# A wide-and-deep recommender kernel whose input tiles are scaled, turned and summed in two parts of 8 and 11 blocks

## The diff under test

The 19 blocks of a tile become two parts, groups 0 and 1 (8 blocks, 12 gathered fields) and groups 2 to 4 (11 blocks, 14 fields and the numerical columns). Each part has its own gather semaphore, sum of squares and scale. All 8 output blocks are multiplied over the first part, ScalarE copies the sums out with scale and bias (no ReLU), and then all 8 over the second part, which VectorE scales and adds (`combine`) before ScalarE's ReLU. Four output blocks share a PSUM bank. The first part of the next tile is turned amid the second part's products, and the second part of a tile amid its own first part's products. Tile 1's first part is turned after block 13 of tile 0. The last tile combines in three blocks of 3, 3 and 2. Behind layer 1, `EARLY` goes from 5 to 3, the pairs of reads and the y blocks are placed otherwise, VectorE aggregates y's statistics as they come, and the first remainder of layer 3's output moves from GpSimd to VectorE, the last root ahead of the last second part.

```diff
+    PARTS = (range(0, 2), range(2, GROUPS))
+    KS = tuple(range(GK * part[0], min(KT, GK * (part[-1] + 1))) for part in PARTS)
+    FIELDS = -(-(KS[0][-1] + 1) * PT // E)
...
-        Y_EVEN, Y_ODD, Y_OWN = {34: 2, 56: 3, 72: 4, 98: 5, 122: 6}, {34: 7, 56: 8, 72: 9}, {132: 0, 143: 1}
-        SHIFT2_AT = {60: 0, 70: 1, 80: 2, 90: 3}
-        TURN_AT = {112: 0, 114: 1, 141: 2, 145: 3, 149: 4}
-        SUM_X_AT = 127
-        EARLY = M1 - 3
+        SUM_H_AT, ASK_AT = 18, 30
+        TURN_B_AT, SUM_B_AT = {36: 2, 37: 3}, 44
+        SHIFT2_AT = {20: 0, 24: 1, 28: 2, 32: 3}
+        DOTS_AT, SPREAD_AT, TURN_AT, SUM_A_AT = 14, 54, {44: 0, 45: 1}, 58
+        Y_AT, Y_AT_B, Y_AT_LAST = {2: 0, 10: 1, 26: 2}, {6: 3, 34: 4}, {4: 3, 22: 4}
+        EARLY = 3
+        LAST_BLOCKS = [range(0, 3), range(3, 6), range(6, 8)]
...
             for q in range(M3 * N2):
-                m, r = cols(q)
-                pool.wait_ge(s_part[0], q + 1)
-                if q >= 2:
-                    pool.wait_ge(s_part[2], q - 1)
-                nc.gpsimd.tensor_tensor(h3_rest[q % 2], h3T[:, m, r], h3p[0][:, m, r], ALU.subtract).then_inc(s_rest, 1)
-                if q:
-                    third_part(q - 1)
-            third_part(M3 * N2 - 1)
+                third_part(q)
...
+            def first_part(t, some):
+                for m in some:
+                    act.wait_ge(s_acc[0], M1 * t + TB * (m // TB + 1))
...
+                    bank, i = acc_bank(t, 0, m)
+                    nc.scalar.activation(hf[t % 2][:, m, :], bank[:, i * PT:(i + 1) * PT], ACT.Identity,
+                                         bias=b1[:, m:m + 1], scale=iv_h[:, t % 2, 0:1]).then_inc(s_pre, 1)
+
+            def relu_h1(t, i):
+                some = blocks_of(t)[i]
+                act.wait_ge(s_comb, 2 * t + i + 1)
+                h = hf[t % 2][:, some[0]:some[-1] + 1, :]
+                nc.scalar.activation(h, h, ACT.Relu).then_inc(s_h1, len(some))
...
+            for t in range(1, TILES - 1):
+                relu_h1(t - 1, 1)
                 sum_squares_h(t - 1)
+                sum_squares(t, 1)
+                first_part(t, range(TB))
                 upper_h(t - 1)
+                for g in PARTS[1]:
+                    upper(t, g)
+                first_part(t, range(TB, M1))
+                park_h(t - 1)
...
+                relu_h1(t, 0)
...
+                sum_squares(t + 1, 0)
+                for g in PARTS[0]:
+                    upper(t + 1, g)
...
             second_part(M3 * N2 - 1)
-            root(9, M3)
...
+            def combine(t, i):
+                some = blocks_of(t)[i]
+                q = slice(some[0], some[-1] + 1)
+                dve.wait_ge(s_pre, M1 * t + some[-1] + 1)
+                dve.wait_ge(s_acc[1], M1 * t + some[-1] + 1)
+                bank, i = acc_bank(t, 1, some[0])
+                n = len(some)
+                v.scalar_tensor_tensor(out=hf[t % 2][:, q, :],
+                                       in0=bank[:, i * PT:(i + n) * PT].rearrange("p (m r) -> p m r", m=n),
+                                       scalar=iv_h[:, t % 2, 1:2], in1=hf[t % 2][:, q, :],
+                                       op0=ALU.mult, op1=ALU.add).then_inc(s_comb, 1)
...
+                combine(t - 1, 1)
+                y_blocks([0])
+                h1_statistics(t - 1, range(M1))
+                hidden_scale(t - 1)
...
+                y_blocks([1])
+                tile_scale(t, 1)
+                for i in PARTS[1]:
+                    lower(t, i)
+                y_blocks([2])
                 if t % 2:
                     row_numbers(t // 2)
+                lower_h(t - 1)
+                y_blocks([3, 4])
...
+                combine(t, 0)
+                tile_scale(t + 1, 0)
+                for i in PARTS[0]:
+                    lower(t + 1, i)
...
             dve.wait_ge(s_arow, GROUPS)
-            read_out(1)
+            read_out(2)
...
             for m in range(M2):
                 h2_statistics(2, [m])
                 read_out(1)
-            read_out(1)
+            read_out(READS - 8)
             h2_statistics(3, range(2))
...
             for t in range(1, TILES):
                 for m in range(M1):
-                    pe.wait_ge(s_h1, M1 * t + m - 1)
-                    for k in range(KT):
+                    if m % TB == 0:
+                        pe.wait_ge(s_comb, 2 * t - 1 + m // TB)
+                    for k in KS[0]:
                         if m == 0 and k % GK == 0:
                             pe.wait_ge(s_lo, GROUPS * t + k // GK + 1)
-                        between(t, KT * m + k)
-                        first(t, m, k, k == 0)
+                        in_first_part(t, len(KS[0]) * m + k)
+                        first(t, m, k)
+                between_parts(t)
+                for m in range(M1):
...
+                    for k in KS[1]:
+                        if m == 0 and k % GK == 0:
+                            pe.wait_ge(s_lo, GROUPS * t + k // GK + 1)
+                        in_second_part(t, len(KS[1]) * m + k - KS[1][0])
+                        first(t, m, k)
```

More of the change, by code:

```diff
@@ L228, in wide_cross_mlp @@
         s_pad = sem("s_pad")
-        s_gath = [sem(f"s_gath{s}") for s in range(SLOTS)]
+        s_gath = [[sem(f"s_gath{s}_{part}") for part in range(2)] for s in range(SLOTS)]
         s_num = [sem(f"s_num{s}") for s in range(SLOTS)]
@@ L242, in wide_cross_mlp @@
         s_xtout, s_xtin = [sem(f"s_xtout{j}") for j in range(2)], [sem(f"s_xtin{i}") for i in range(BACK)]
-        s_acc = sem("s_acc")
+        s_acc, s_pre, s_comb = [sem(f"s_acc{part}") for part in range(2)], sem("s_pre"), sem("s_comb")
         s_h1 = sem("s_h1")
@@ L300, in tp_bank, with acc_bank, landed, blocks_of @@
             return start_banks[g] if t == 0 else tp[(t + g) % 2]
[L302 to L309, removed]
+        def acc_bank(t, part, m):
+            if part and t == TILES - 1:
+                i = [m in some for some in LAST_BLOCKS].index(True)
+                return [*acc, yb[0]][i], m - LAST_BLOCKS[i][0]
+            return (yb if t == 0 and part else acc)[m // TB], m % TB
+        def landed(t, part):
+            return 16 * (NT - FIELDS if part else FIELDS) * (t // SLOTS + 1)
+        def blocks_of(t):
+            return LAST_BLOCKS if t == TILES - 1 else [range(0, TB), range(TB, M1)]
         L3_FIRST = [(q, k) for k in range(2) for q in range(len(ring3))]
@@ L329, in spill @@
                 s = t % SLOTS
-                sp.wait_ge(s_gath[s], landed(t))
+                for part in range(2):
+                    sp.wait_ge(s_gath[s][part], landed(t, part))
                 sp.wait_ge(s_num[s], 16 * (t // SLOTS + 1))
@@ L579, in _ @@
             t = TILES - 1
[L580 removed]
+            relu_h1(t - 1, 1)
+            sum_squares_h(t - 1)
+            sum_squares(t, 1)
+            first_part(t, range(TB))
+            upper_h(t - 1)
+            for g in PARTS[1]:
+                upper(t, g)
+            first_part(t, range(TB, M1))
+            relu_h1(t, 0)
             root(2, EARLY)
[L582 to L583 removed]
+            for k in range(EARLY):
                 upper_w2(k)
[L585 to L587 removed]
+            relu_h1(t, 1)
+            relu_h1(t, 2)
             root(3, M1 - EARLY)
+            times_p(t - 1)
+            spread_rows(t // 2)
             for k in range(EARLY, M1):
                 upper_w2(k)
+            times_p(t)
             sum_squares_h(t)
@@ L1200, in turn @@
                 s = t % SLOTS
-                if g == 0:
-                    pe.wait_ge(s_gath[s], landed(t))
+                for part in range(2):
+                    if g == PARTS[part][0]:
+                        pe.wait_ge(s_gath[s][part], landed(t, part))
+                if g == PARTS[1][0]:
                     pe.wait_ge(s_num[s], 16 * (t // SLOTS + 1))
@@ L1216, in turned_times, with dots @@
                 for k in some:
-                    mm(out[:, 0:2 * n], x[:, 0, k, :], numbers(k, 2 * n), start=(k == 0), stop=False)
-                    last = mm(out[:, 0:n], x[:, 1, k, :], numbers(k, n), start=False, stop=(k == KT - 1))
-                return last
-            def dots(t, g):
-                if g == 0 and t % 2 == 0 and t:
+                    mm(out[:, 0:2 * n], x[:, 0, k, :], numbers(k, 2 * n), start=(k == some[0]), stop=False)
+                    last = mm(out[:, 0:n], x[:, 1, k, :], numbers(k, n), start=False, stop=(k == some[-1]))
+                return last
+            def dots(t, part):
+                if part == 0 and t % 2 == 0 and t:
                     pe.wait_ge(s_rownum, t // 2)
-                if g == 0 and t == 3:
+                if part == 0 and t == 3:
                     pe.wait_ge(s_shift2r, 1)
-                o = 8 * (t % 2)
-                last = turned_times(side[:, o:o + 8], xT[t % 2], lambda k, n: al[:, k, :, :].rearrange("p s i -> p (s i)")[:, 0:n], 3,
-                                    range(GK * g, GK * g + width(g)))
```

(103 more changed lines are left out.)

344 lines of the change are left out of this document (179 added, 165 removed).

## The program it belongs to

```python
B = 2048; NT, V, E = 26, 6250, 90; NUM = 13; D = 26 * 90 + 13   # 2353 inputs
emb = emb_tables[arange(NT)[None, :], categorical_input]
x = concatenate([emb.reshape(B, -1), numerical_input], axis=1)
h = bn(relu(x @ w1.T + b1), g1, be1)        # 1024 wide, bn over the batch
h = bn(relu(h @ w2.T + b2), g2, be2)        # 512
h = h @ w3.T + b3                           # 256
xc = x
for i in range(3):
    s = xc @ cross_alphas[i]
    xc = xc * s[:, None] + cross_bias[i] + xc
z = bn(concatenate([xc, h], axis=1), bn_g, bn_b)
y = sigmoid(z @ wf.T + bf)
```

## Where the time went without the edit

| what | value |
|---|---|
| median of 3 runs | 716.75 us (714.16 to 717.63) |
| profiled execution, its own time | 716.58 us |
| its span in the trace | 714.6 us |
| mean granted TensorE clock | 0.974 of full speed |
| TensorE busy | 636.3 us (89%), 9484 matmuls |
| VectorE busy | 478.2 us (67%) |
| ScalarE busy | 316.0 us (44%) |
| GpSimd busy | 440.6 us (62%), of which gathers (line 413) 394.3 us |
| chain that ended last, by engine | PE 75%, DVE 11%, POOL 6%, ACT 4%, issue 3%, DMA 1% |

### One profiled run, no edit

How to read it: one execution, slowest core, us unless ns; L and a number is a source line. 1 busy time by engine, 2 the same in 40 slices (tenths; PEclk the granted TensorE clock), 3 DMA queues, 4 the chain that set the end, 5 groups by cost and what they waited for, 6 DMA issues and landing times.

```text
span 714.6 us, 21747 instructions
## 1 busy us (share of the span) xinstructions
PE 636.3 (89%) x9484; PEld 572.2 (80%) x9484; DVE 478.2 (67%) x1375; ACT 316.0 (44%) x510; POOL 440.6 (62%) x453
## 2 busy tenths in 40 slices
PE   0059699997999999999999999999999999899993
PEld 0049599997999999999999999999999965454453
DVE  5879244757484865858496666749475889888764
ACT  0076455233534643463455245435533445333463
POOL 5777777777777777777777777777730002114174
PEclk9999889999999999999999999999999999999995
DMA  8963545544553535355445454545320476348500
GB/s 308 405 148 38 106 68 106 100 76 65 110 134 42 136 39 137 39 136 108 69 69 107 71 109 69 123 54 139 39 54 3 149 291 258 139 146 309 217 12 1
DMA packets 25631, 84.52 MB, mean 118 GB/s; under 512 B 9904, under 2 KB 10304, under 8 KB 21184
## 3 DMA queue, kind: packets, MB, share of 16 engines
q0 software_dynamic: 13312, 19.20, 24.6%
q1 hardware_dynamic: 12224, 63.94, 23.0%
HBM read 57.68 MB, written 25.42 MB: 116 GB/s over the span
## 4 chain that ended last, share of the span: by engine, by line
PE 75%; DVE 11%; POOL 6%; ACT 4%; issue 3%; DMA 1%; SPq 0%; DVEq 0%; POOLq 0%
PE acc L1179 18%; PE acc L1181 18%; PE acc L1180 18%; PE tp L1210 5%; PE yb L1255 4%; POOL nat L413 3%; DVE xT_sb L757 2%; POOL arena L440 2%; ACT xT_sb L467 2%; PE tp L1179 2%; PE tp L1180 2%; PE tp L1181 2%; PE side L1186 1%; PE tiny L1176 1%; PE side L1218 1%
## 5 line engine op out<-in xcount | busy, mean ns | idle before, releaser
L413 POOL DMA_INDIRECT nat<-table,index x416 | 394.3, 948 | 131.6 <-issue 126.2
L1179 PE MATMUL acc<-xT_sb,arena 128*128 128x128 f16 x2304 | 405.8, 220 | 3.3 <-DVE xT_sb L757 3.3
L1180 PE MATMUL acc<-xT_sb,arena 128*128 128x128 f16 x2304 | 405.8, 220 | 0.0
L1181 PE MATMUL acc<-xT_sb,arena 128*128 128x128 f16 x2304 | 405.8, 220 | 0.0
L1179 PEld LDWEIGHTS acc<-xT_sb,arena 128*128 128x128 f16 x2304 | 228.5, 99 | 4.1 <-DVE arena L765 4.1
L1180 PEld LDWEIGHTS acc<-xT_sb,arena 128*128 128x128 f16 x2304 | 226.9, 98 | 1.5
L1181 PEld LDWEIGHTS acc<-xT_sb,arena 128*128 128x128 f16 x2304 | 226.8, 98 | 0.0
L479 ACT ACTIVATE arena<-acc,vec_sb,iv_h 128x128 f32<-128x128 f32 x128 | 57.7, 458 | 182.6 <-PE acc L1267 179.9
L827 DVE SCALAR_TENSOR_TENSOR yb<-spread,vec_sb,yb 128x256 f32<-128x256 f32 x304 | 126.8, 482 | 7.1 <-PE yb L1255 5.5
L421 POOL TENSOR_TENSOR arena<-arena 128x512 f16<-128x512 f32 x16 | 24.4, 1527 | 129.2 <-ACT arena L614 129.2
L467 ACT ACTIVATE xT_sb<-tp,sc_x 128x512 f16<-128x512 f32 (+1 forms) x77 | 49.6, 665 | 84.0 <-DVEq L750 59.5
(11 more groups left out here) (284 smaller groups left out, 892.4 us busy)
## 6 DMA issues: line engine op xcount, KB each, us to landing
x_spill<-nat SPq DMA_DIRECT2D x10, 1176.5 KB, 5.8
arena<-w1t SPq DMA_DIRECT2D x4, 2048.0 KB, 17.7
h_spill<-arena SPq DMA_DIRECT2D x16, 512.0 KB, 3.5
nat<-table,index POOLq DMA_INDIRECT x416
arena<-h_spill SPq DMA_DIRECT2D x3, 2048.0 KB, 8.2
xt_spill<-xT_sb SPq DMA_DIRECT2D x4, 1216.0 KB, 5.6
nat<-xt_spill SPq DMA_DIRECT2D x4, 1216.0 KB, 6.5
w_raw<-x_spill SPq DMA_DIRECT2D x4, 1176.5 KB, 5.7
```

The lines of the kernel that those rows point to most:

```text
L413: nc.gpsimd.indirect_dma_start(nat[:, s, f * E:(f + 1) * E], None, table_rows, bass.IndirectOffsetOnAxis(ap=index[:, t, f:f + 1], axis=0), ...
L1179: mm(out, w(0), x(0), start=first, stop=False)
L1180: mm(out, w(0), x(1), start=False, stop=False)
L1181: return mm(out, w(1), x(0), start=False, stop=last)
```

## A guess before measuring

TensorE was taken to bound the kernel, the gathers limiting the loop's gain. 716.75 - 15 (loop) + 4 (shorter cover) + 2 (read-outs) - 6.5 (end) = 701.25 us; predicted 702 us, 8 times in 10 between 693 and 713.

## On the chip

Run time went up by 6.0%.

| | before | after |
|---|---|---|
| median | 716.52 us (714.16 to 717.63) | 758.86 us (754.23 to 765.18) |
| ratio to before | | 1.0604, 95% interval 1.0569 to 1.064 |
| span of the profiled execution | 714.6 us | 754.9 us |
| mean granted TensorE clock | 0.974 | 0.959 |
| TensorE busy | 636.3 us | 653.5 us |

The change makes the kernel 6% slower. Ratios are of fast executions alone (two of the four with the last sum of squares first, the profiled one among them, were in a slower state at a lower granted clock), so a ratio can differ a little from the quotient of two medians.

The account below looks back on a forecast made before the run.

Parts of the forecast that it names:

- The loop loses perhaps 3 us more of its idle time: Layer 1's product loop: same number of products per tile, perhaps 3 us less idle time, which was about 1 us a tile.
- The rival, VectorE making TensorE wait in each tile: Layer 1's loop: two combines and scales per tile, 33.9 us a tile, time about 723 us; slower given 0.07.
- The start, 11.5 us earlier: Seam of tiles 0 and 1: half of tile 1's chain moves amid tile 0, products start about 11.5 us earlier.
- The end of the loop, bounded by the gathers at 556 us: End of layer 1: pauseless gathers to 526.3 us, then the last tile's work, allow 556 us against 574.3 before.
- the 559.5 forecast: End of layer 1's loop: taken as 559.5 us, 15 us gained.
- Behind layer 1, 4 us for the shorter cover: After the last tile: EARLY from 5 to 3 removes eight covering product triples; TensorE waits about 4 us.
- Two more read-outs, 2 us: Ahead of layer 3's fold: two more read-outs cost about 2 us.
- The end, 6.5 us earlier: Program's end: GpSimd's alternating chain loses half its operations, ScalarE sets the pace, some 6.5 us earlier.
- the whole gain hoped for: Layer 1's loop: 15 us gained by its end.

Follow-up runs that it names:

- the last sum of squares first: Changed kernel with ScalarE's order behind the last tile altered: last hidden tile's sum of squares first, two scalings of x last; 760.5 us, ratio 1.0537.

## Looking back

### Why the prediction was wrong

The prediction was 702 us, faster by 2%; measured were 758.9 us, 42 more than before. The main cause is the order of the engines' lists in layer 1's loop. TensorE stood at step 58 of a tile's second part for the next tile's sum of squares, which ScalarE held back behind a ReLU, which waited for VectorE's combine, which came behind y blocks and row numbers. With ScalarE's ReLU put behind that sum, and nothing else but a wait that this order needs, the kernel took 728.2 us instead of 758.9, and TensorE's waits for the squares fell from 27.2 to 4.2 us.

- **"The loop loses perhaps 3 us more of its idle time", that is, gets 3 us faster.** This is the step that failed. From the sum of squares of hidden tile 1 to that of tile 14 the loop took 424.9 us before and 449.1 after, 24.2 us more. I had read TensorE's waits of 1 us a tile as what there was to win, and had not followed the new chain TensorE, VectorE, ScalarE, TensorE through one tile. The profile before showed VectorE busy 67% of the time, and that average says nothing about when it comes to the one instruction that others wait for.
- **The rival, VectorE making TensorE wait in each tile.** The place was right and the price nearly so (33.9 us a tile; measured from tile 1 to 14: 449.1 / 13 = 34.5), but I gave the whole side of "slower" 7%. As a matter of load it was wrong: with ScalarE's ReLU moved most tiles take 30.9 or 31.5 us with the same work on VectorE.
- **The start, 11.5 us earlier.** It was 3.3 us at the end of tile 1. I took the end of tile 0's products as fixed. But the first part's scale and lower halves now stand amid VectorE's search for w1's largest value, so the products that ask for w1's scale ran at 42.0 us instead of 37.1. Then VectorE stood 5.7 us, until 73.7 us, for the sum of tile 1's first part, with the last four lower halves of w1 behind it in its list. The last of them started at 81.9 us instead of 69.4, and tile 0's products waited for them (4.0 us).
- **The end of the loop, bounded by the gathers at 556 us.** The gathers did run from 6.3 to 528.7 us. With the ReLU moved, w2's work spread and the order behind the last tile mended together (716.5 us), the products of layer 1 ended at 560.8 us, close to the 559.5 forecast. That is luck as much as reading: TensorE waits for no gather in that loop either, so the pace of 30.9 and 31.5 us a tile set this end, and no run shows the bound at work.
- **Behind layer 1, 4 us for the shorter cover.** The term was mis-sized: up to VectorE's last aggregate of y, 12.9 us were lost (55.5 us from layer 1's last product instead of 42.6). With `EARLY` at 3, VectorE's row numbers and the lower half of hidden tile 14 in the chain to the fold, and ScalarE's two scalings ahead of the last sum of squares, TensorE waited 1.4, 6.5 and 3.2 us, then ran at half clock to 621 us; before it waited for nothing there. The product with the means was done 21.8 us after the last product instead of 15.5, with 5 us less work ahead of it. With ScalarE's order altered alone it was done after 18.9 us, and no gain in the time is shown. Altering all of it, on top of the mended loop, gave 5.7 us (722.15 to 716.47). How much belongs to each of the parts is open.
- **Two more read-outs, 2 us.** From the last aggregate of y to the first scale of the fold of w3: 50.6 us before, 53.5 after, so 2.9 us. About right.
- **The end, 6.5 us earlier.** It became 2.8 us longer (from that scale to the end of the span 47.1 us before, 49.9 after). The 8 outputs themselves gained only 2.0 us (21.9 to 19.9). ScalarE sets no pace of its own there, since it waits for VectorE's remainder in each step: copy 0.62, remainder 0.68, second copy 0.62, next output 0.77 us, 2.65 us from one step to the next instead of 2.35. I had added up ScalarE's own operations and left out that VectorE's stood between them. Three things beside it took more than these 2.0 us. Ahead of the outputs TensorE waited 1.6 and 2.9 us and its clock was at 0.50 from 713.3 to 716.7 us (1.7 us lost). Behind the last root VectorE's last remainder stands amid the root's chain (1.2 us). And the last 1.8 us come behind the result: it has landed at 752.6 us, but GpSimd's closing instruction (DRAIN) runs from its last operation on, 9.7 us (10.0 before), to 754.3 us. These are readings of the traces; no run took them apart.
- **What I did not see at all: the clock.** Tile 2's 11.4 us more (50.1 instead of 38.7) were in part a halved clock from 140 to 153 us. With the ReLU moved it still took 44.3 us; with w2's products spread and its reduction moved to tile 1 as well, 37.9 us at full clock.

With all orders mended the kernel takes 716.5 us, as long as before: it gains 13.5 us up to the end of layer 1's products and loses them behind it. No run takes these 13.5 us apart. The traces put 7.0 of them before the last aggregate of y (49.6 us behind the last product; before 42.6), where VectorE's y blocks start 9.9 us later; the rest lies behind it.

### What to carry to other kernels

When a stage is cut in two, follow one whole round of the new chain through every engine's list: for each instruction that another engine waits for, ask what stands ahead of it that it does not need. A small instruction behind a long one costs the long one's time, in each round, and moving one line can be worth more than the whole gain hoped for (30.6 us here against 15). Two defects in one stretch hide each other: spreading the shift products or moving the reduction alone shortened nothing (762.5 and 754.8 us, one execution each), and both together gave 6.1 us once the order was mended (728.2 to 722.15).

### What the runs showed of the hardware

The granted clock can fall without a wait. Four blocks of 16 float32 matmuls of one column each, with four steps of ordinary products between the blocks, were followed by the clock's fall from 1.00 to 0.50 at 140 us, TensorE being recorded as busy for all of the two windows before and after; a block then took 3.52 us instead of 1.90. Placed like this the clock fell in all four profiled kernels; with ten steps between the blocks, as before the change, or with the blocks spread over the tile, it stayed at 1.00 in all four. The Trainium skill, in its page TensorE: Matmul & The Clock Gate, section HAM oscillation, ascribes such falls to gaps in which the engine idles. The trace agrees for the waits (behind the wait of 5.7 us in tile 2 the clock was 0.50 from 156 to 162 us), but not for this stretch, and there the measurement decides.

What a wait costs is therefore more than its length, and not the same each time. In the changed kernel's profile the same wait of 2.4 us was followed by a fall of the clock at 263 us (tile 5, 35.2 us in all) and by none at 329 us (tile 7, 33.7 us). With 23.0 us fewer waits for the squares (27.2 to 4.2) the program was 30.6 us faster; between the profiled executions TensorE's busy time fell by 8.2 us for the same matmuls, which is what the clock gave back.

The end of a program can lie behind its result. With the output landed at 752.6 us, the program ended at 754.9 us, behind GpSimd's DRAIN of 9.7 us; in the kernel before both were done together (714.2 and 714.3 of 714.6 us).
